# Gathering by edge block instead of by item, with the attention passes as straight code on VectorE and TensorE

### Which function is being tuned?

```python
def gcn_conv(x, src, dst, W, b):
    h = x @ W
    deg = segment_sum(ones, dst) + 1.0
    dinv = rsqrt(deg)
    norm = dinv[src] * dinv[dst]
    agg = segment_sum(h[src] * norm[:, None], dst) + h * (dinv * dinv)[:, None]
    return agg + b

def gat_layer(x, src, dst, W, a_s, a_d, b):        # 4 heads of 64; src and dst with self-loops
    h = (x @ W).reshape(N, H, F)
    al_s, al_d = einsum('nhf,hf->nh', h, a_s), einsum('nhf,hf->nh', h, a_d)
    e = leaky_relu(al_s[src] + al_d[dst], 0.2)
    emax = segment_max(e, dst)
    ee = exp(e - emax[dst])
    alpha = ee / (segment_sum(ee, dst)[dst] + 1e-16)
    return segment_sum(alpha[:, :, None] * h[src], dst).reshape(N, H * F) + b

x = x + gcn_net(layernorm(x))          # gcn_conv, relu, gcn_conv, relu, two dense layers
x = x + small_mixture(layernorm(x))    # 4 experts, 2 chosen, and a shared one
x = x + gat_net(layernorm(x))          # three gat_layers
x = x + large_mixture(x)               # 8 experts, 2 chosen
```

### What was edited?

All five passes gather each block of edges once, 784 in place of 832 gathers a pass, into a ring of 48 row slots. An item finds its slot through a table in memory on the core, read into registers (`net.flat_items`, with the item's tile behind it); further tables tell how many steps of blocks must have landed for a step of items (`need_of`), and how many items must be done before a step of slots is free again (`free_of`). GpSimd waits in the middle of each step for the landing of the step before and counts `landed`. In the attention passes VectorE multiplies one item at a time, ScalarE picks the logits of each item by itself and writes the weights straight into PSUM, VectorE and TensorE are written without a loop, and the chain of maxima is begun at the head of a superstep. The stage that prepares the edges builds the tables and no longer brings the sources into the order of items.

```diff
+BSTEPS = -(-KT // (2 * HALF)) * 2
+RB = 6 * HALF
...
+def gather_blocks(pool, net, table, slots, index, gathered, indexed, go, landed, freed):
+    def row(s, j):
+        pool.indirect_dma_start(slots[:, s * HALF + j, :], None, table,
+                                bass.IndirectOffsetOnAxis(ap=index[:, s, j:j + 1], axis=0)).then_inc(gathered[s], 16)
+    def step(q, s, turn, first=False):
+        if not first:
+            pool.wait_ge(freed, pool.value_load(net.free_of[0:1, bass.ds(q, 1)], min_val=1, max_val=NIP))
+            pool.sem_inc(go, 1)
+        pool.wait_ge(indexed, q + 1)
+        pool.sem_inc(go, 1)
+        for j in range(HALF // 2):
+            row(s, j)
+        if not (first and s == 0):
+            pool.wait_ge(gathered[(s - 1) % 6], (turn if s else turn - 1) * P + P)
+            pool.sem_inc(landed, 1)
+        for j in range(HALF // 2, HALF):
+            row(s, j)
+    for s in range(6):
+        step(s, s, 0, first=True)
+    with pool.Fori(1, BSTEPS // 6) as i:
+        for s in range(6):
+            step(i * 6 + s, s, i)
+    for s in range(2):
+        step(BSTEPS - 2 + s, s, BSTEPS // 6)
+    pool.wait_ge(gathered[1], (BSTEPS // 6) * P + P)
+    pool.sem_inc(landed, 1)
...
-                gather_rows(pool, table, rows, net.src_of, index, gathered, indexed, go, summed,
-                            lambda q: (q - DEPTH + 1) * HALF, own_index=False)
+                gather_blocks(pool, net, table, rows, index, gathered, indexed, go, landed, summed)
...
                 def sum_up(q, s, turn, fresh=False):
-                    pe.wait_ge(gathered[s], turn * P + P)
+                    pe.load(slot, net.flat_items[:, bass.ds(q * SUP, HALF)])
+                    pe.wait_ge(landed, pe.value_load(net.need_of[0:1, bass.ds(q, 1)], min_val=1, max_val=BSTEPS))
+                    pe.sem_inc(reached, 1)
                     if make:
                         pe.wait_ge(made, q + 1)
                     else:
@@ -696,7 +776,8 @@
                     for j in range(HALF):
                         if not (fresh and j < 4):
                             pe.wait_ge(added, q * HALF + j - 3)
-                        pe.matmul(sums[j % 4][:, 0:width], onehot[:, s, j, :], rows[:, s, j, :],
+                        at = pe.snap(slot[j], min_val=0, max_val=RB - 1) * width
+                        pe.matmul(sums[j % 4][:, 0:width], onehot[:, s, j, :], flat_rows[:, bass.ds(at, width)],
                                   start=True, stop=True).then_inc(summed, 1)
...
-                def hold_weights(b, s):
-                    dve.wait_ge(raised, b + 1)
-                    ch.mark(dve.tensor_copy(weight, tails[:, :, 0:HEADS]))
-                def multiply(b, s, m):
-                    pair, in_half = slice(2 * m, 2 * m + 2), slice(2 * m % HALF, 2 * m % HALF + 2)
-                    half = msg[:, (2 * s + m // 4) % RING, in_half, 0:D]
-                    dve.tensor_tensor(half.rearrange("p j (h f) -> p j h f", f=HID),
-                                      rows[:, s, pair, 0:D].rearrange("p j (h f) -> p j h f", f=HID),
-                                      over(weight[:, pair, :], HID), ALU.mult).then_inc(ready, 1)
+                def multiply(b, s, k):
+                    row = flat_rows[:, bass.ds(dve.snap(slot[k % HALF], min_val=0, max_val=RB - 1) * GW, D)]
+                    out = msg[:, (2 * s + k // HALF) % RING, k % HALF, 0:D]
+                    dve.tensor_tensor(out.rearrange("p (h f) -> p h f", f=HID), row.rearrange("p (h f) -> p h f", f=HID),
+                                      over(weight[b % 2][:, k, :], HID), ALU.mult).then_inc(ready, 1)
+                def load_items(b, u):
+                    dve.load(slot + tile[u * HALF:(u + 1) * HALF],
+                             net.flat_items[:, (b * 2 + u) * SUP:(b * 2 + u + 1) * SUP])
...
-                def superstep(b, s, turn_next, first=False, last=False):
-                    n = (s + 1) % RING
+                def superstep(b, s):
+                    first, last = b == 0, b == NS - 1
+                    n, turn_next = (b + 1) % RING, (b + 1) // RING
+                    dve.wait_ge(raised, b + 1)
+                    load_items(b, 0)
+                    multiply(b, s, 0)
                     if not first:
                         add(b - 1, 12)
-                    hold_weights(b, s)
+                    multiply(b, s, 1)
                     if not first:
                         add(b - 1, 13)
-                    ch.wait()
-                    multiply(b, s, 0)
+                    if not last:
+                        scan_ahead(b + 1, n, turn_next)
+                    multiply(b, s, 2)
+                    if not last:
+                        scan_back(b + 1, n)
                     if not first:
                         add(b - 1, 14)
-                    multiply(b, s, 1)
+                    multiply(b, s, 3)
                     if not first:
                         add(b - 1, 15)
-                    dve.load(tile[0:8], net.t_of[0:1, bass.ds(b * SUP, 8)])
+                    if not last:
+                        join_parts(b + 1)
                     if first:
                         ch.mark(dve.memset(from_right[:, SUP - 1:SUP], -BIG))
                     else:
                         fade_sums(b)
-                    dve.load(tile[8:16], net.t_of[0:1, bass.ds(b * SUP + 8, 8)])
-                    multiply(b, s, 2)
+                    multiply(b, s, 4)
+                    if not last:
+                        begin_logits(b + 1, n)
+                    multiply(b, s, 5)
                     ch.wait()
                     add(b, 0, first)
                     if not last:
-                        scan_ahead(b + 1, n, turn_next)
+                        meet(b + 1)
                     add(b, 1)
                     if not last:
-                        scan_back(b + 1, n)
-                    multiply(b, s, 3)
+                        carry(b + 1)
+                    multiply(b, s, 6)
+                    multiply(b, s, 7)
                     add(b, 2)
                     if not last:
-                        join_parts(b + 1)
+                        spread_out(b + 1)
                     add(b, 3)
-                    if not last:
-                        begin_logits(b + 1, n)
-                    multiply(b, s, 4)
+                    load_items(b, 1)
+                    multiply(b, s, 8)
+                    multiply(b, s, 9)
...
-                superstep(0, 0, 0, first=True)
-                with dve.Fori(0, turns - 1) as i:
-                    ch.enter(i, RING * marks)
-                    for s in range(RING):
-                        superstep(i * RING + 1 + s, (1 + s) % RING, i + (2 + s) // RING)
-                    ch.leave(turns - 1)
-                for b in range(NS - RING, NS):
-                    superstep(b, b % RING, (b + 1) // RING, last=b == NS - 1)
+                for b in range(NS):
+                    superstep(b, b % RING)
...
                 def pick(b, s, turn):
+                    act.wait_ge(landed, act.value_load(net.need_of[0:1, bass.ds(b * 2 + 1, 1)], min_val=1,
+                                                       max_val=BSTEPS))
+                    act.sem_inc(reached, 1)
                     for u in range(2):
-                        act.wait_ge(gathered[2 * s + u], turn * P + P)
-                    act.activation(cols[:].rearrange("p h k -> p k h"), rows[:, s, :, D:GW], ACT.Copy)\
-                        .then_inc(picked, 1)
+                        act.load(slot, net.flat_items[:, bass.ds((b * 2 + u) * SUP, HALF)])
+                        for j in range(HALF):
+                            at = act.snap(slot[j], min_val=0, max_val=RB - 1) * GW + D
+                            last = act.activation(cols[:, :, u * HALF + j], flat_rows[:, bass.ds(at, HEADS)], ACT.Copy)
+                    last.then_inc(picked, 1)
...
-                def raise_(b):
+                def raise_(b, n):
                     act.wait_ge(shifted, b + 1)
-                    act.activation(tails[:, :, 0:HEADS], diff[:, 0:SUP], ACT.Exp).then_inc(raised, 1)
+                    act.activation(weight[n], diff[:, 0:SUP], ACT.Exp).then_inc(raised, 1)
+                    act.activation(tails[:, :, 0:HEADS], diff[:, 0:SUP], ACT.Exp).then_inc(kept, 1)
...
-                    if k % 2 == 0:
-                        pe.wait_ge(ready, b * (SUP // 2) + k // 2 + 1)
+                    pe.wait_ge(ready, b * SUP + k + 1)
...
-                def superstep(b, s, turn, turn_next, first=False, last=False):
-                    n = (s + 1) % RING
-                    pe.wait_ge(loaded[s], turn * 16 + 16)
+                def superstep(b, s):
+                    first, last = b == 0, b == NS - 1
+                    n, turn_next = (b + 1) % RING, (b + 1) // RING
+                    pe.wait_ge(loaded[s], b // RING * 16 + 16)
                     sum_up(b, s, 0, first)
+                    if not last:
```

(76 more changed lines are left out.)

155 lines of the change are left out of this document (94 added, 61 removed).

### Where does the old version spend its time?

The page is one execution under the profiler, slowest core; times in us unless marked ns, Lnnn a source line. Parts: engine busy times, 40 slices in busy tenths (PEclk is TensorE's granted clock), DMA queues, the critical chain, the costliest instruction groups (busy, mean ns, idle before and its releaser), DMA issues. The chain is left out here.

```text
span 7845.9 us, 105393 instructions
## 1 busy us (share of the span) xinstructions
PE 5030.0 (64%) x21871; PEld 3584.3 (46%) x21873; DVE 3963.9 (51%) x11254; ACT 1173.2 (15%) x3527; POOL 4408.9 (56%) x4638
## 2 busy tenths in 40 slices
PE   2454554433334896777774778775677774489996
PEld 2444444433333554444443444443444442477875
DVE  9533333211114214777776677777577776811012
ACT  5111111000000221000003000003000002222221
POOL 9277777577774002777771777772677773022221
PEclk9766666555556787777777777777778776599998
DMA  0334343222221003656663565563565664155656
GB/s 9 105 131 133 129 133 120 76 77 80 77 80 38 8 0 126 190 182 191 189 187 104 181 190 185 186 189 96 185 190 184 188 190 141 38 164 172 181 171 198
DMA packets 613008, 1058.18 MB, mean 135 GB/s; under 512 B 195797, under 2 KB 364956, under 8 KB 612764
## 3 DMA queue, kind: packets, MB, share of 16 engines
q1 hardware_dynamic: 422592, 605.82, 23.3%
q0 software_dynamic: 183808, 443.70, 19.9%
q10 hardware_dynamic: 6364, 6.40, 0.2%
HBM read 913.69 MB, written 140.93 MB: 134 GB/s over the span
## 5 line engine op out<-in xcount | busy, mean ns | idle before, releaser
L1493 POOL DMA_INDIRECT x<-gat_rows,gat_pass_index x2496 | 2375.7, 952 | 830.3 <-issue 726.9
L1905 PE MATMUL gat_pass_sum<-gat_pass_msg,gat_pass_onehot 128*128 128x264 f32 x4992 | 2050.5, 534 | 525.3 <-DVE gat_pass_msg L1563 351.6
L535 POOL DMA_INDIRECT gcn_pass_rows<-gcn_rows,gcn_pass_index x1664 | 1574.0, 946 | 651.0 <-issue 457.1
L1905 PEld LDWEIGHTS gat_pass_sum<-gat_pass_msg,gat_pass_onehot 128*128 128x128 f32 x4992 | 1020.6, 241 | 1157.5 <-DVE acc L1552 620.1
L699 PE MATMUL gcn_pass_sum<-gcn_pass_rows,gcn_pass_onehot 128*128 128x128 f32 (+1 forms) x3328 | 767.8, 425 | 1204.4 <-DMA gcn_pass_rows<-gcn_rows,gcn_pass_index 1204.4
L699 PEld LDWEIGHTS gcn_pass_sum<-gcn_pass_rows,gcn_pass_onehot 128*128 128x128 f32 x3328 | 722.2, 329 | 1251.7 <-issue 1138.6
L656 DVE TENSOR_TENSOR acc<-acc,gcn_pass_sum 128x128 f32 (+1 forms) x1664 | 423.5, 255 | 1540.2 <-PE gcn_pass_sum L699 1356.6
L1552 DVE TENSOR_TENSOR acc<-acc,gat_pass_sum 128x264 f32 x2496 | 1049.1, 420 | 185.0 <-issue 123.2
L1563 DVE TENSOR_TENSOR gat_pass_msg<-x,gat_pass_weight 128x512 f32<-128x512 f32 x1248 | 838.9, 672 | 61.9 <-issue 61.7
L2448 DVE TENSOR_SCALAR moe_xe<-moe_x,moe_scale,moe_shift 128x256 f32<-128x256 f32 x112 | 55.7, 539 | 794.9 <-DMA moe_w<-in_L_ffn_W_dram 784.3
L2395 POOL DMA_INDIRECT slot_rows<-moe_y,moe_target x112 | 110.1, 983 | 596.2 <-DVEq L2458 577.4
(11 more groups left out here) (394 smaller groups left out, 5604.0 us busy)
## 6 DMA issues: line engine op xcount, KB each, us to landing
gat_pass_onehot<-hot SPq DMA_DIRECT2D x156, 1024.0 KB
moe_w<-in_L_ffn_W_dram SPq DMA_DIRECT2D x112, 1024.0 KB
gat_pass_hot_t<-hot_t SPq DMA_DIRECT2D x156, 512.0 KB
hot<-gcn_pass_onehot SPq DMA_DIRECT2D x104, 512.0 KB, 3.4
gcn_pass_onehot<-hot SPq DMA_DIRECT2D x104, 512.0 KB
x<-gat_rows,gat_pass_index POOLq DMA_INDIRECT x2496
gcn_pass_rows<-gcn_rows,gcn_pass_index POOLq DMA_INDIRECT x1664
hot_t<-gcn_pass_turned_sb SPq DMA_DIRECT2D x104, 256.0 KB, 2.1
```

The source lines that it names most:

```text
L535: pool.indirect_dma_start(slots[:, h, j, :], None, table, bass.IndirectOffsetOnAxis(ap=index[:, h, j:j + 1], axis=0))\
L1493: pool.indirect_dma_start(rows[:, s // 2, s % 2 * HALF + j, :], None, table, bass.IndirectOffsetOnAxis(ap=index[:, s, j:j + 1], axis=0))\
L1905: pe.matmul(sums[k % 4][:, 0:MW], onehot[:, s, k, :], msg[:, (2 * s + k // HALF) % RING, k % HALF, :], start=True, stop=True).then_inc(sum ...
```

### How long did it take before?

| | |
|---|---|
| median of 3 runs | 7836.94 us (7834.14 to 7841.62) |
| profiled execution: its time, its span | 7848.53 us, 7845.9 us |
| busy, share of the span: PE, DVE, POOL, ACT | 64%, 51%, 56%, 15% |
| busy in the stretch 3920 to 4120 us (first attention pass): PE, DVE, POOL | 153.7, 152.6, 151.5 of 200 us |
| DMA share and PE clock in that stretch | 0.60, 0.79 |
| gathers, convolution and attention passes | 1664 and 2496 |

### Faster or slower?

Change in run time: +5.9%.

The changed kernel takes 8297.55 us (8290.96 to 8311.20), the kernel before 7839.28 us on the same chip: 1.0586 of it, 95% interval 1.0567 to 1.0604. It is slower by 458 us where 222 us less were forecast.

The account below looks back on a forecast made before the run. GpSimd's issue of indirect gathers was taken to bound all five passes. From 7837 us, minus 300 for fewer gathers, plus 75 for waits and register reads, plus 5 for preparing edges, came 7617; predicted 7,615 us, range 7,520 to 7,770.

Parts of the forecast that it names:

- Fewer gathers are worth 60 us a pass: In all five passes on GpSimd: 784 gathers in place of 832 save 60 us a pass, 300 us in five.
- 0.15 us a step: On GpSimd in all five passes: register read and landing wait per eight gathers cost 0.15 us, 75 us in all.
- the time from the last gather to its landing, 5.5 us: On GpSimd: rows picked 5.5 us after a step's last gather, so a wait behind four gathers costs a few tenths.
- VectorE's extra microsecond a superstep: Attention passes: 16 multiplications of about 400 ns for 8 of 672 add a us, fitting into 3.3 us idle.
- Some 4 us of picking: Attention passes: 16 small copies lengthen landing to scan by some 4 us; earlier scan and 48-row ring should cover it.
- The loops made straight: Loops that become straight code were claimed to be off the path, with no cost in the sum.
- the ring of 48 rows suffices: Ring of 48 gathered rows, with the earlier scan, should cover some 4 us more from landing to scan.
- The strongest way to the other side: GpSimd's landing wait and register load over 0.62 us a step cancel the gain; at 1.0, about 8,030 us; slower: chance 0.10.

### Why was the prediction wrong?

**The main cause.** In the attention passes the consumers, not GpSimd, set the pace after the change: a superstep of 16 items takes 23 us where GpSimd would have needed 18.9. Four things that the change brings or enlarges hold them up, each shown by taking it out. Picking the logits by 16 small copies on ScalarE: with one copy in their place, its register reads gone too, 7978 us in place of 8298 (319 less). The scans at the head of the superstep: put back behind its first sum, 8030 us (267 less). Row numbers copied by block ahead of the exponential: with twelve slots in place of six 8179 us (118 less). VectorE's reads of 32 registers a superstep: taken out alone 8222 us (76 less), but 208 us once the other three are out. With all four out, the gathered rows, their logits and their places being left out too, the kernel takes 7679 us, 0.978 of the kernel before. The parts overlap, so the single gains don't add up. Two things are not set apart. The kernel before read 16 of the 32 registers already, at 0.4 us of idle time a superstep in place of 1.7, so that the two figures for the reads are an upper bound on what the change added. And TensorE's granted clock fell in the first attention pass from 0.79 to 0.70, a superstep of the changed kernel lasting 21.5 us at 0.79 and 23.0 at 0.68; over 3100 to 3950 us it was 0.75 with the scans put back and 0.77 with one copy as pick, but 0.70 with twelve slots and without VectorE's reads, so the two large gains hold a part that goes with the clock, and its size stays open.

**Fewer gathers are worth 60 us a pass: right, where GpSimd sets the pace.** The two convolution passes fell from 1048 us each to 989 and 986 us. In the attention passes GpSimd did not set the pace.

**0.15 us a step for GpSimd's register read and its wait for the landing: too much in the convolution passes, too little at full pace in the attention passes.** The first lost nothing (1.248 us a gather). With the four causes out, an attention pass lost 27 us to the landing, 0.28 us a step, and took 1052 us, 25 less than before the change. The prediction read the time from the last gather to its landing, 5.5 us, from the wrong row: the gather that ended at 4005.64 is the 14th of its superstep of 16, and the last is this one (kernel before, timeline 4004 to 4013 us):

```profile
4007.19 0.94 POOL L1493 DMA_INDIRECT x<-gat_rows,gat_pass_index  x1 [0.30 <-issue]
```

Its rows were picked 3.0 us after its end, at 4011.10, and not 5.5; over the 52 supersteps of that pass it was 1.8 to 6.5 us. The Trainium skill, "Perfetto Trace Analysis", section "DMA Instruction — SWDGE (GPSIMD)", says that the profiled end of such an instruction is the end of writing descriptors and not of the data's movement; the trace agrees, as the pick that waited for the rows came those 1.8 to 6.5 us after the last gather's end.

**VectorE's extra microsecond a superstep, for 16 multiplications in place of 8, fits, since 3.3 us were idle: the step that failed first.** The multiplication was sized rightly (409 ns measured, about 400 said). But the sum compared busy time with idle time, as if each engine could use its idle time freely. The superstep is a ring over engines that each work in order: pick, transposition, scan, 16.3 us of VectorE's steps with small matmuls between, exponential, filling, next pick. After the change it took 22.9 us with VectorE idle for over 7 of them. VectorE's register loads, 0.84 us of idle time for 16 registers, were not in the sum at all.

**Some 4 us of picking, which the earlier scan should cover: sized rightly, placed wrongly.** The picks with their register reads take 3.9 us (1.18 and 2.73). They begin when ScalarE is done with the last superstep, and the scan, moved to the head of the superstep, leaves VectorE only a few short instructions to do meanwhile; so it stood 2.6 us at the scan. The earlier place made the picks dearer instead of covering them: with the scans put back the kernel gained 267 us. The Trainium skill, "Perfetto Trace Analysis", section "Optimizing Scalar/DVE Operations", says that each operation carries an overhead of data access, and that grouping helps if the engine is saturated. The trace agrees with the first: a pick of 4 columns takes 208 ns, one of 64 took 0.31 us. It also shows a case where one copy in place of the 16 picks and their register reads saved 319 us though ScalarE is only 18% busy, since its instructions lie on the ring.

**The loops made straight are off the path; the ring of 48 rows suffices.** The second held: with the four causes out GpSimd lost no time waiting for a slot. No run set the straight code apart from the rest.

**The strongest way to the other side** was GpSimd's own waits at over 0.62 us a step. The kernel did get slower, but GpSimd's waits for landings were not the reason, 24 us in the three attention passes of the changed kernel; its 613 us of waiting for VectorE were a consequence, as they were gone when the four causes were out.

### What carries over to other kernels?

When the engine that sets the pace is made faster, follow one item through all engines round to the next one, waits and order included, and compare that ring with the new pace; busy shares and idle sums don't tell it. Looking up places through registers costs twice, in the reads and in the instructions that can no longer be grouped, so count both at the place where they stand. And when a table runs ahead by another measure than its consumer (blocks and items), look at the end of the pass, where the lag is largest, for copies that wait in front of work that could go on.

### What was not expected of the hardware?

- Reading 16 values into registers cost VectorE a bare stretch of 0.84 us, reading 8 cost ScalarE 0.58, about 50 to 70 ns a value; the engine ran dry meanwhile.
- On GpSimd a register read and two further waits per eight gathers did not show at all in the convolution passes: 1.248 us a gather with them, 1.25 without.
- In the third attention pass of the changed kernel each sixth superstep from the twelfth on lasted 26 to 31 us. In the first of these ScalarE stands 4.18 us before its picks and 4.03 us among them, put down to nothing but "issue"; its loop turns every six supersteps. With one copy as pick no such superstep is seen. The Trainium skill, "Runtime: NRT & Kernel Launch", section "Instruction fetch mechanics", says that a taken branch whose target is not at hand forces a fetch of instructions; that would fit, but no run here sets it apart. ScalarE's lines of the first of these supersteps (6035 to 6075 us):

```profile
6052.46 0.83 ACT L1855 ACTIVATE gat_pass_cols<-x 128x4 f32 x6 [4.18 <-issue]
6057.32 0.33 ACT L1855 ACTIVATE gat_pass_cols<-x 128x4 f32 x2 [4.03 <-issue]
```
